# One one-hot buffer per group of a body and one for further ranges, and b2 as a column added by the Relu, in a two-layer graph network

## The edit

`oh` holds five buffers in place of four: one for the first product of each of the four groups of a body, and a fifth for all further ranges (before: two and two, by the parity of the group). The semaphore `s_mm` starts at 4 in place of 2, so a first one-hot waits for the product four back in place of two back; additions and the one-hots of further ranges ask for 2 more, and so wait for the same products as before. `deg` is one column that is used again. `b2` is loaded as two columns, and ScalarE's Relu adds it, in two instructions in place of one; VectorE's scaling of the sums of the second layer no longer adds it.

```diff
-        oh = sb("oh", [P, 4, GB, WN])
+        oh = sb("oh", [P, 5, GB, WN])
...
-        b2r = sb("b2r", [P, D])
+        b2c = sb("b2c", [P, 2])
...
-        deg = sb("deg", [P, NW])
+        deg = sb("deg", [P, 1])
...
-        credit = {s_mm[0]: 2, s_mm[1]: 2, s_ad[0]: 1, s_ad[1]: 1, s_T: 1, s_tc: 1, s_h: 1, s_z: 2,
+        credit = {s_mm[0]: 4, s_mm[1]: 4, s_ad[0]: 1, s_ad[1]: 1, s_T: 1, s_tc: 1, s_h: 1, s_z: 2,
...
-            sp.dma_start(b2r[:], b2.rearrange("(a n) -> a n", a=1).to_broadcast([P, D])).then_inc(s_w, 16)
+                sp.dma_start(b2c[:], b2.rearrange("(k p) -> p k", p=P)).then_inc(s_w, 16)
...
-                    mm = pe.matmul(psA[0:WN, bass.ds(bank, W)], oh[:, 2 * (slot % 2) + later, b, :],
+                    mm = pe.matmul(psA[0:WN, bass.ds(bank, W)], oh[:, R if later else slot, b, :],
...
+                two_behind = cv + 2
                 at = acc[0:WN, bass.ds(v.snap(wq, min_val=0, max_val=NW) * RW, W)]
-                v.wait_ge(s_mm[l], cv)
+                v.wait_ge(s_mm[l], two_behind)
                 v.wait_ge(s_ad[l], cv)
...
-                at = (2 * (i % 2) + later) * OH
+                at = (R if later else i) * OH
                 g = (ga, gb)[i % 2]
                 blk = v.snap(g, min_val=0, max_val=(NGG - 2) * 4) + (G0 * GB - C0 + (4 if i in (1, 2) else 0))
                 v.wait_ge(s_mm[l], free)
...
-                        mark_groups(l, i, nb, w, 1, v.snap(need, min_val=1, max_val=NG * NW + 2))
+                        mark_groups(l, i, nb, w, 1, v.snap(need, min_val=1, max_val=NG * NW + 2) + 2)
                         add_product(l)
                         step(w)
                         v.reg_add(need, c, 1)
...
-                v.scalar_tensor_tensor(out=mean[0:WN, :], in0=acc[0:WN, bass.ds(at, D)],
-                                       scalar=rdeg[0:WN, bass.ds(i, 1)], in1=b2r[0:WN, :],
-                                       op0=ALU.mult, op1=ALU.add).then_inc(s_t2, 1)
+                v.tensor_scalar(mean[0:WN, :], acc[0:WN, bass.ds(at, D)],
+                                rdeg[0:WN, bass.ds(i, 1)], None, ALU.mult).then_inc(s_t2, 1)
...
-                act.activation(tT.rearrange("p a n -> p (a n)")[:, 0:2 * WN], psT[:, 0:2 * WN],
-                               ACT.Relu).then_inc(s_tc2, 1)
+                for m in range(2):
+                    ins = act.activation(tT[:, m, :], psT[:, m * WN:(m + 1) * WN], ACT.Relu, bias=b2c[:, m:m + 1])
+                ins.then_inc(s_tc2, 1)
```

More of the change, by code:

```diff
@@ L1072, in dense1 @@
                 v.wait_ge(s_ad[0], v.snap(c, min_val=1, max_val=NG * NW + 2))
-                v.tensor_scalar(deg[0:WN, bass.ds(i, 1)], acc[0:WN, bass.ds(at + D, 1)], 1.0, None,
+                v.tensor_scalar(deg[0:WN, :], acc[0:WN, bass.ds(at + D, 1)], 1.0, None,
                                 ALU.max).then_inc(s_dg, 1)
                 v.wait_ge(s_dg, i * 2 + 1)
-                v.reciprocal(rdeg[0:WN, bass.ds(i, 1)], deg[0:WN, bass.ds(i, 1)]).then_inc(s_dg, 1)
+                v.reciprocal(rdeg[0:WN, bass.ds(i, 1)], deg[0:WN, :]).then_inc(s_dg, 1)
                 v.wait_ge(s_dg, i * 2 + 2)
```

## What the kernel has to compute

```python
def _sage_conv(x, src, dst, W_l, b_l, W_r):
    msgs = x[src]
    agg = jax.ops.segment_sum(msgs, dst, num_segments=N_NODES)
    deg = jax.ops.segment_sum(jnp.ones((src.shape[0],), x.dtype), dst, num_segments=N_NODES)
    mean = agg / jnp.maximum(deg, 1.0)[:, None]
    return mean @ W_l + b_l + x @ W_r
h = jax.nn.relu(_sage_conv(x, src, dst, W1_l, b1, W1_r))
h = jax.nn.relu(_sage_conv(h, src, dst, W2_l, b2, W2_r))
return _layernorm(x + h @ W3 + b3, axis=-1)
```

## Where the time went without the edit

| | before |
|---|---|
| time, median of 3 | 3368.6 us |
| profiled execution: time | 3364.33 us |
| its span | 3362.5 us |
| TensorE matmul busy | 2783.4 us (83%) |
| VectorE busy | 1461.4 us (43%) |
| ScalarE busy | 485.2 us (14%) |
| GpSimd busy | 2413.2 us (72%) |
| mean granted TensorE clock | 0.942 of full |
| chain that ended last | GpSimd 28%, TensorE 26%, issue 18%, VectorE's sequencer 14%, VectorE 7%, DMA 6% |
| products (L505), matmuls | 1620.7 us busy, 6416 |
| gathers (L418) | 2448, some 0.99 us each |
| one-hots (L930) | 594.0 us busy, 802, 741 ns each |

### Its profile

How to read it: one execution, slowest core, us unless ns; L and a number is a source line. 1 busy time by engine, 2 the same in 40 slices (tenths; PEclk the granted TensorE clock), 3 DMA queues, 4 the chain that set the end, 5 groups by cost and what they waited for, 6 DMA issues and landing times.

```text
span 3362.5 us, 61431 instructions
## 1 busy us (share of the span) xinstructions
PE 2783.4 (83%) x13209; PEld 2312.8 (69%) x13210; DVE 1461.4 (43%) x3300; ACT 485.2 (14%) x1411; POOL 2413.2 (72%) x2455
## 2 busy tenths in 40 slices
PE   4877898899899899778866778888888879878877
PEld 3545677677677678667755567767777768767765
DVE  5666655555555555433323333333333333333332
ACT  2001001101111011011110111111112112212112
POOL 4765676677677677667757777777777777777775
PEclk7899999999999999989988889999999989999998
DMA  4443577577677667777755657757757757757743
GB/s 119 128 132 117 171 226 234 171 224 233 198 220 233 212 211 239 229 220 218 208 176 172 188 170 216 218 174 217 223 176 225 216 167 224 219 162 233 214 127 109
DMA packets 496456, 653.01 MB, mean 194 GB/s; under 512 B 184190, under 2 KB 414580, under 8 KB 493141
## 3 DMA queue, kind: packets, MB, share of 16 engines
q0 software_dynamic: 117504, 321.02, 32.2%
q1 hardware_dynamic: 298036, 254.07, 24.6%
q10 hardware_dynamic: 80800, 76.82, 7.5%
HBM read 581.29 MB, written 70.40 MB: 194 GB/s over the span
## 4 chain that ended last, share of the span: by engine, by line
POOL 28%; PE 26%; issue 18%; DVEq 14%; DVE 7%; DMA 6%; SPq 1%; ACT 0%; ACTq 0%; PEldq 0%; PEld 0%; POOLq 0%
POOL ring L418 28%; PE ps L505 15%; PE ps L576 3%; DMA ring<-z_rows,scol 3%; DVEq L918 3%; PE psY L620 3%; DVEq L938 2%; DVE oh L972 2%; PE psY L609 2%; DVE acc L908 1%; DVE oh L930 1%; PE psB L550 1%; DVEq L915 1%; DMA ring<-in_x,scol 1%; DVEq L972 1%
## 5 line engine op out<-in xcount | busy, mean ns | idle before, releaser
L505 PE MATMUL ps<-ring,oh 128*125 128x257 f32 (+1 forms) x6416 | 1620.7, 404 | 406.7 <-DMA ring<-z_rows,scol 213.6
L505 PEld LDWEIGHTS ps<-ring,oh 128*125 128x125 f32 x6416 | 1246.3, 199 | 689.7 <-issue 494.7
L418 POOL DMA_INDIRECT ring<-in_x,scol x1224 | 1207.2, 986 | 526.9 <-issue 348.1
L418 POOL DMA_INDIRECT ring<-z_rows,scol x1224 | 1205.3, 985 | 397.9 <-issue 358.8
L930 DVE SCALAR_TENSOR_TENSOR oh<-dcol,cf,iota 128x500 f32<-128x500 int16 x802 | 594.0, 741 | 1125.9 <-PE ps L505 872.8
L576 PE MATMUL ps<-scratch 128*125 128x257 f32 (+1 forms) x2000 | 476.4, 385 | 12.4 <-issue 6.5
L576 PEld LDWEIGHTS ps<-scratch 128*125 128x125 f32 x2000 | 453.3, 294 | 27.8 <-issue 12.0
L908 DVE TENSOR_TENSOR acc<-ps,acc x806 | 339.6, 421 | 275.3 <-issue 237.4
L550 PE MATMUL psB<-oh 128*128 (+1 forms) x540 | 161.5, 390 | 95.7 <-DVE oh L972 94.9
L1238 ACT COPY work<-psY 125x256 f32<-125x256 f32 x100 | 37.2, 372 | 1356.4 <-PE psY L609 1356.4
L1273 ACT ACTIVATE work<-psT 128x250 f32<-128x250 f32 x100 | 38.0, 380 | 1220.2 <-PE psT L671 1220.2
(11 more groups left out here) (120 smaller groups left out, 1116.0 us busy)
## 6 DMA issues: line engine op xcount, KB each, us to landing
scratch<-counts SPq DMA_DIRECT2D x200, 312.5 KB
scratch<-in_x SPq DMA_DIRECT2D x114, 512.0 KB
scratch<-z_rows SPq DMA_DIRECT2D x114, 512.0 KB
counts<-scratch SPq DMA_DIRECT2D x25, 1250.0 KB
work<-in_x ACTq DMA_DIRECT2D x200, 125.0 KB
ring<-in_x,scol POOLq DMA_INDIRECT x1224
ring<-z_rows,scol POOLq DMA_INDIRECT x1224
scratch<-in_x SPq DMA_DIRECT2D x114, 128.0 KB
```

The costliest lines, as they stand in the source:

```text
L418: pool.indirect_dma_start(ring[:, slot, b, 0:D], None, rows_dram, bass.IndirectOffsetOnAxis(scol[:, n - C0:n - C0 + 1], 0)).then_inc(rows[ ...
L505: mm = pe.matmul(psA[0:WN, bass.ds(bank, W)], oh[:, 2 * (slot % 2) + later, b, :], ring[:, slot, b, 0:W], start=(b == 0), stop=(b == nb - 1))
```

## A guess before measuring

Gathers pace the second aggregation, and GpSimd's standing for late-freed ring slots the first; 75 us from the first and 0 to 10 us from the second, with small costs, led to 3294 us, range 3235 to 3342 us.

## Measured

Run time went down by 1.4%.

| | before | after |
|---|---|---|
| time, median | 3370.36 us (6 runs, 3364.28 to 3380.14) | 3323.34 us (6 runs, 3316.77 to 3327.55) |
| ratio to before | | 0.9855, 95% interval 0.9836 to 0.9874 |
| profiled execution: time | 3364.33 us | 3320.69 us |
| its span | 3362.5 us | 3318.7 us |
| GpSimd busy | 2413.2 us | 2399.0 us |

The kernel is 1.45% faster, 47 us. The forecast was 3294 us with a range of 3235 to 3342 us.

What follows compares the result with a forecast made beforehand.

Steps and rivals of the forecast that it cites:

- the 2.26 us that the forecast put on a stretch: First aggregation, product's end to addition (705.20 to 707.46): the addition would follow at once, 2.26 us less per serial stretch.
- somewhat under half: First aggregation: of GpSimd's 166.7 us of standing for ring slots that TensorE freed late, 75 us would come back.
- The pattern that the forecast had read: First aggregation: TensorE idles about 2.2 us once per four-group body, some 60 bodies with chunks, 132 us at most.
- Nothing that VectorE does sooner can shorten that half: Second aggregation: GpSimd issues a gather every 1.25 us without standing, so earlier VectorE work cannot shorten it.
- The split Relu and the extra addition: Split Relu costs ScalarE some 0.25 us per range, off the path; the extra register addition per sum costs little.
- The strongest case against: First half also paced by gathers and extra register additions; early one-hots only move standing; 3380 us; chance of slower 0.04.
- only 0 to 10 us to the second half: Second aggregation: the change was to give 0 to 10 us there.

## Afterwards

### Why the forecast was right, and what was mis-sized in it

**The main cause.** VectorE used to wait for the product two back before it built a group's one-hot; now it builds it earlier, and the whole gain hangs on this. With that old wait put back, and all else of the change kept, the kernel took 3376.5 us against 3371.6 us of the kernel before (ratio 1.0015, 1.0001 to 1.0030), while the whole change gave 3323.3 against 3370.4 us (0.9855, 0.9836 to 0.9874). The early one-hot is worth about 1 - 0.9855 / 1.0015 = 1.6%, and the rest of the change (register addition, split Relu, `b2` column) takes about 5 us of it back (0.3 to 10 us). From the kernel before to the kernel after, the gain is 35 us in the first aggregation and 10 us in the second. These are net sums. Put beside kernels with the same rest, the early one-hot moved the end of the first aggregation's gathers from 1740.8 us to 1698.1 us (43 us; old wait in both aggregations, then in the second alone) and made the second 16 to 19 us shorter (1566.7 and 1569.5 us with the early one-hot, 1585.5 and 1585.7 us with the old wait and the same rest). These lengths come from one traced execution of each kernel. By the median times the second aggregation's part is smaller: the ratio falls from 1.0015 to 0.9972 where the first aggregation keeps the old wait, some 14 us, and from 0.9876 to 0.9855 where it does not, some 7 us, with overlapping intervals.

**The mechanism in the first aggregation: right.** The forecast said that the one-hot and the table loads behind it would leave the path from a product's end to the next, that GpSimd would stand less for ring slots, and that this gains in the first aggregation and next to nothing in the second. The addition now starts 0.75 us after the product's end where it started 2.26 us after it, and the product that waits for the one-hot behind it came 1.5 us sooner in the stretch compared. That is less than the 2.26 us that the forecast put on a stretch. With the old wait in the second aggregation only, the first one's gathers still ended at 1698.1 us (1699.0 us with the whole change, 1734.4 us before). GpSimd's wait for TensorE there fell from 166.7 to 135.7 us.

**The size in the first aggregation: the mis-sized term.** The forecast took "somewhat under half" of those 166.7 us, 75 us, as what the early one-hot would give back. It measured 31.5 us of standing, and 35.4 us in all with the gathers' shorter busy time. The 166.7 us hold the usual gap before each of 77 gathers; without it 146.6 us were to be had. And a share of the total fits only if the standing comes from the one-hot everywhere alike. It does not, as the times of the gathers show when they are cut into bodies of 16, four groups of 4 gathers each (worked out from the trace; standing is idle time over the usual 0.31 us before a gather):

| bodies of the first aggregation (76) | before | after |
|---|---|---|
| bodies that stood under 3 us: number, standing | 18, 29.6 us | 11, 14.8 us |
| bodies that stood 3 us or more: number, standing | 13, 117.0 us | 12, 100.3 us |
| bodies that did not stand | 45 | 53 |

The pattern that the forecast had read, one serial stretch of 2.2 us per body, would show as small standings, the first line of the table: they were halved, but there were only 29.6 us to be had. Four fifths of the standing (117.0 of 146.6 us) were in 13 bodies:

| bodies that stood 3 us or more before | before | after |
|---|---|---|
| the first two (to 72 us) | 22.2 us | 20.6 us |
| five between 221 and 385 us | 38.0 us | 38.6 us |
| one each at 601, 867, 1128 and 1408 us, where one crowded range gives way to the next | 48.4 us | 36.9 us |
| at 1467 and 1701 us | 8.2 us | 4.0 us |

Most of this was late for other reasons than a group's one-hot. Waits of TensorE in the five bodies' beginning, in the kernel after from 190 to 237 us:

```profile
PE psB L550 <- DVE oh L973: 7.6, 17, 0.9
PE ps L505 <- DVE acc L909: 1.5, 2, 1.0
```

TensorE waited there for the counts' one-hots, 17 times, and for no group's one-hot at all; VectorE was busy for 34.33 of the 47 us. At the third turn (1100 to 1134 us after):

```profile
PE psB L550 <- DVE oh L973: 5.1, 2, 4.8
...
PE ps L505 <- DVE oh L931: 1.7, 2, 1.4
```

One wait of 4.8 us for a count one-hot stands beside 1.7 us for groups' one-hots. And at the last turn (1370 to 1420 us after):

```profile
PE ps L505 <- issue: 13.2, 1, 13.2
PE ps L505 <- DVE oh L931: 10.2, 2, 10.0
```

TensorE stood 13.2 us at once with no wait on VectorE that the profile shows, and the chain of this window gives 28.9% of it to the load of rows for the dense matrices (14.43 us in one piece, from 1375.65 us). It stood another 10.0 us for one group's one-hot; the kernel before has a wait of 10.0 us there too, so building the one-hot earlier did not help at this place.

So the 75 us had to come from the small standings (30 us) and whatever the large ones gave, which was 17 us together (117.0 to 100.3). What sets each of the large ones was read from the traces and not tried by itself.

**"Nothing that VectorE does sooner can shorten that half", said of the second aggregation: wrong.** The forecast saw rightly that GpSimd never stood there, and took the length of a gather as fixed. It is not: a gather that starts while a one-hot runs is held. Two gathers beside a one-hot, timeline of the kernel after:

```profile
1907.64 0.95 POOL L418 DMA_INDIRECT ring<-z_rows,scol  x1 [0.30 <-issue]
1907.64 0.42 DVE L909 TENSOR_TENSOR acc<-ps,acc  x1 [6.68 <-PE ps L505]
1908.57 0.74 DVE L931 SCALAR_TENSOR_TENSOR oh<-dcol,cf,iota 128x500 f32<-128x500 int16 x1 [0.51 <-issue]
1908.89 1.24 POOL L418 DMA_INDIRECT ring<-z_rows,scol  x1 [0.30 <-issue]
...
1928.03 0.95 POOL L418 DMA_INDIRECT ring<-z_rows,scol  x1 [0.30 <-issue]
...
1929.04 0.74 DVE L931 SCALAR_TENSOR_TENSOR oh<-dcol,cf,iota 128x500 f32<-128x500 int16 x1 [0.51 <-issue]
1929.28 1.31 POOL L418 DMA_INDIRECT ring<-z_rows,scol  x1 [0.30 <-issue]
```

Both held gathers end 0.82 us after their one-hot's end (1908.57 + 0.74 = 1909.31 and 1908.89 + 1.24 = 1910.13; 1929.04 + 0.74 = 1929.78 and 1929.28 + 1.31 = 1930.59). The gather beside an addition (1907.64) took its usual 0.95 us. Because GpSimd hardly stands in this half, the time from its first gather's start to its last one's is the gathers' busy time plus 371.5 to 371.9 us, in all six kernels:

| kernel | product that the second aggregation's first one-hot of a group waits for | gathers over 1.05 us | gathers busy | first to last gather |
|---|---|---|---|---|
| before the change | two back | 142 | 1205.3 us | 1577.2 us |
| after, old wait in both aggregations | two back | 159 | 1213.9 us | 1585.5 us |
| after, old wait in the second | two back | 168 | 1214.2 us | 1585.7 us |
| after | four back | 103 | 1194.8 us | 1566.7 us |
| after, old wait in the first | four back | 109 | 1197.6 us | 1569.5 us |
| after, one-hots twice | four back | 269 | 1235.1 us | 1606.7 us |

Three executions with the old wait lie at 1577 to 1586 us and two with the early one-hot at 1567 to 1570 us; making each one-hot twice added 40.0 us, and the gathers' own time rose by 40.3 us. That one-hots lengthen gathers is thus shown, and also that the early ones do so less often. Why they meet fewer gather starts (in the second aggregation a gather started 0.10 to 0.55 us after a one-hot's start 141 times before the change and 108 times after it) is not: it is a matter of how the two engines' rhythms fall, and was not tried.

The Trainium skill, page "SBUF — State Buffer", section "Who interferes with whom", says that a VectorE instruction with two SBUF inputs contends with a GpSimd instruction that reads SBUF, over a shared read interface; its section "Summary: rules for kernel authors" adds that the second of the two to issue is blocked until the first finishes. The one-hot (destinations and iota, both in SBUF) against the gather (offsets in SBUF) behaves so when the one-hot is first, 0.82 us after its end being when the held gather ends; the additions, with one input in PSUM, held none of the 73 gathers of the kernel after that started between 0.10 us behind an addition's start and 0.20 us before its end (0.95 us at most). That the read interface is what the two share is the page's account; no run here takes it apart. The other order, a gather that holds the one-hot for its whole length, is not borne out here: all 802 one-hots of the kernel after took 737 to 807 ns, though many started while a gather ran.

**The rest of the forecast.** The range held, on its upper side. The split Relu and the extra addition were called cheap: together with all else but the wait they cost about 5 us, 0.15% (0.01 to 0.30%), near the edge of what the runs can tell. The strongest case against, that early one-hots only move the standing elsewhere, did not come: 53 bodies do not stand now, where it was 45. As the forecast gave only 0 to 10 us to the second half, its 10 us fell inside by luck: the amount fits, the cause is one that the forecast did not have.

### What to carry to other kernels

A total of waiting says what there is to win only after it is cut into its events: a repeated stretch of 2.2 us can free the small waits, and here those were 30 of 147 us, while the large ones, in 13 of 76 bodies, mostly stayed. Where an engine is paced by its own instructions, look at the spread of their lengths and not at the median: the long ones show what another engine does to them. An instruction that waits only for its output buffer to come free can be given a buffer more, and what this is worth is best tested by putting back the wait alone.

### What the runs showed of the hardware that was not expected

A gather's instruction takes 0.947 us on GpSimd (median). When it starts 0.10 to 0.55 us after the start of a one-hot of VectorE with both inputs in SBUF, it lasts until 0.82 us after the one-hot's end, up to 1.46 us: all 108 such gathers of the second aggregation in the kernel after, and all 141 in the kernel before, were held so. Of 37 in the second aggregation of the kernel after that started less than 0.10 us behind a one-hot's start, 35 kept their 0.95 us. In the kernel before this lengthening summed to 46 us in the second aggregation (busy time less 1224 x 0.947 us), after to 36 us, and with one-hots made twice to 76 us.

One-hots are not the only VectorE instructions that do it. VectorE's scaling of the sums, which reads one tile and one column from SBUF and writes SBUF, held a gather in the same way (11.54 + 0.35 = 11.89 and 11.68 + 1.02 = 12.70, 0.81 us later, counted from 1900 us):

```profile
1911.54 0.35 DVE L1096 TENSOR_SCALAR work<-acc,rdeg 125x256 f32 x1 [0.49 <-DVE acc L909]
1911.68 1.02 POOL L418 DMA_INDIRECT ring<-z_rows,scol  x1 [0.30 <-issue]
```

In the first aggregation the count one-hots do it too: in the kernel after, 42 gathers over 0.975 us end 0.82 us (within 0.03) after the end of an instruction of L970 and 47 after one of L973.
